# One turn's order and the last turns' weights, gathers and saves rearranged in a fused convolution, attention and expert kernel

**Trace summary.** How to read it: one execution, slowest core, us unless ns; L and a number is a source line. 1 busy time by engine, 2 the same in 40 slices (tenths; PEclk the granted TensorE clock), 3 DMA queues, 4 the chain that set the end, 5 groups by cost and what they waited for, 6 DMA issues and landing times. The chain is left out here.

```text
span 2255.0 us, 33125 instructions
## 1 busy us (share of the span) xinstructions
PE 1833.1 (81%) x9872; PEld 1076.4 (48%) x9872; DVE 1389.9 (62%) x3080; ACT 1224.9 (54%) x2741; POOL 1107.1 (49%) x1035
## 2 busy tenths in 40 slices
PE   4688989899989999999999999989999976544610
PEld 1234444455555555555555555555555545334510
DVE  3345576657776869585959596868776573560024
ACT  2345576566666756575758475657565754232310
POOL 2110122525756657475746464747464764367144
PEclk9899999799989999989999999999997966575555
DMA  4000011234434444354434444444444555446421
GB/s 155 15 17 17 1 44 31 77 91 109 135 104 134 117 116 133 101 138 111 132 106 125 119 124 114 134 112 126 104 123 109 162 133 150 118 109 189 119 62 45
DMA packets 330963, 234.59 MB, mean 104 GB/s; under 512 B 122848, under 2 KB 315232, under 8 KB 330656
## 3 DMA queue, kind: packets, MB, share of 16 engines
q1 hardware_dynamic: 297824, 199.75, 31.9%
q0 software_dynamic: 26624, 26.93, 4.7%
q10 hardware_dynamic: 6336, 5.79, 0.9%
HBM read 169.67 MB, written 62.66 MB: 103 GB/s over the span
## 5 line engine op out<-in xcount | busy, mean ns | idle before, releaser
L1487 PE MATMUL conv_bank<-act,w_hi 128*128 128x512 f16 x2400 | 746.3, 393 | 60.6 <-POOL act L1377 43.9
L1429 POOL DMA_INDIRECT xs_dram<-rows,slot x416 | 477.9, 1149 | 138.9 <-issue 122.7
L1443 POOL DMA_INDIRECT got<-es_dram,slot x416 | 408.1, 981 | 255.3 <-issue 123.9
L1377 POOL TENSOR_TENSOR act<-full,act 128x512 f16<-128x512 f32 x128 | 174.3, 1387 | 678.2 <-ACT act L1103 678.2
L1487 PE MATMUL conv_bank<-act,w_lo 128*128 128x512 f16 x1200 | 469.5, 391 | 0.0
L1487 PEld LDWEIGHTS conv_bank<-act,w_hi 128*128 128x128 f16 x2400 | 236.5, 100 | 371.1 <-issue 109.8
L1239 ACT ACTIVATE xT<-double 128x256 f32<-128x256 f32 x176 | 66.4, 377 | 312.6 <-PE double L1598 237.0
L1487 PEld LDWEIGHTS conv_bank<-act,w_lo 128*128 128x128 f16 x1200 | 119.9, 100 | 155.0 <-issue 17.3
L1587 PE MATMUL double<-xT,expert 64*128 64x128 f32 x1216 | 126.6, 334 | 79.3 <-DVE arena L860 31.4
L1598 PE MATMUL double<-expert,hid 128*128 128x64 f32 x1216 | 182.7, 302 | 4.1 <-ACT hid L1243 4.1
L1598 PEld LDWEIGHTS double<-expert,hid 128*128 128x128 f32 x1216 | 177.3, 224 | 8.0 <-issue 3.9
(11 more groups left out here) (259 smaller groups left out, 3383.3 us busy)
## 6 DMA issues: line engine op xcount, KB each, us to landing
expert<-in_experts SPq DMA_DIRECT2D x596, 128.5 KB
x_tile<-xs_dram SPq DMA_DIRECT2D x176, 128.0 KB
es_dram<-o_tile SPq DMA_DIRECT2D x176, 128.0 KB
x_room<-in_x SPq DMA_DIRECT2D x16, 768.0 KB, 4.5
stream<-tok_dram SPq DMA_DIRECT2D x16, 768.0 KB
tok_dram<-tm SPq DMA_DIRECT2D x16, 576.0 KB
xs_dram<-rows,slot POOLq DMA_INDIRECT x416
got<-es_dram,slot POOLq DMA_INDIRECT x416
```

What stands on the lines that cost most here:

```text
L1377: last = pool.tensor_tensor(halves(k, 1)[:, w], full_of(k)[:, w], halves(k, 0)[:, w], ALU.subtract)
L1429: pool.indirect_dma_start(xs_dram[s.no % XR], bass.IndirectOffsetOnAxis(ap=slot[0:p, s.no % GR, m, col:col + 1], axis=0), rows[0:p, rows_a ...
L1443: pool.indirect_dma_start(got[0:p, col - first, m, :], None, es_dram[s.no % ER][0:s.slots * QR], bass.IndirectOffsetOnAxis(ap=slot[0:p, s. ...
L1487: mm = pe.matmul(dst, wt[k][:, o:o + T], src[:, half, w_in, :, kh:kh + J], start=(n == 0), stop=(n == last_n))
```

**Old kernel.**

| | before |
|---|---|
| median of 3 runs | 2263.46 us (2259.12 to 2264.54) |
| profiled execution | 2256.79 us, span 2255.0 us |
| TensorE matmul busy | 1833.1 us (81%) |
| VectorE busy | 1389.9 us (62%) |
| ScalarE busy | 1224.9 us (54%) |
| GpSimd busy | 1107.1 us (49%) |
| mean granted TensorE clock | 0.849 |

**Task.**

```python
def _L0_attn_ref(x, ...):
    def step(carry, inp):
        M, n, m = carry
        m_next = jnp.maximum(lf + m, li)
        i_s = jnp.exp(li - m_next); f_s = jnp.exp(lf + m - m_next)
        M = f_s[:, :, None] * M + i_s[:, :, None] * (vt[:, :, None] * kt[:, None, :])
        n = f_s * n + i_s * kt
        h = jax.nn.sigmoid(op) * (einsum(M, qt) / jnp.maximum(jnp.abs(sum(n * qt)), 1e-06))
...
def _L0_ffn_ref(x, ...):
    topk_vals, topk_idx = jax.lax.top_k(x @ gate_w + gate_b, 2)
    topk_w = jax.nn.softmax(topk_vals, axis=-1)
    h = jax.nn.relu(jnp.einsum('bsh,ehf->bsef', x, w1) + b1)
    expert_out = jnp.einsum('bsef,efh->bseh', h, w2) + b2
    sel = jnp.take_along_axis(expert_out, topk_idx[:, :, :, None], axis=2)
    y = x + jnp.sum(topk_w[..., None] * sel, axis=2)
    return layernorm(y) * gamma + beta
...
    h = concatenate([_L0_tok_ref(x, ...), txt], axis=1)
    h = h + _L0_attn_ref(_layernorm(h), ...)
    h = h + _L0_ffn_ref(_layernorm(h), ...)
```

**Change tried.** In a turn: step 7 of TensorE goes ahead of the second half of the third convolution's product (and its place in `SEQ`), ScalarE's eviction of it goes between two gates, VectorE's combination goes ahead of the second norm's gains, and the normaliser goes ahead of the biases of place 10. In the late turns: at most one step a place from turn 19 on (three before), weight loads of one slot a place rather than three, begun at place 6, a second gather buffer `got` that lies over the masked scores `st` and is used from turn 20 on, and the save of the last group's rows with the load of its logits issued by ScalarE's queue rather than SyncE's.

```diff
@@ plan
-                for _ in range(3 if t >= NG + 3 else 2 if t >= NG and 6 <= here % PLACES < 9 else 1):
+                for _ in range(2 if NG <= t < NG + 3 and here % PLACES in (6, 8, 9) else 1):
...
-                            open_from[s.no] = t * PLACES + (6 if t < NG + 3 else 3, 12, 12, 14)[gap]
+                            open_from[s.no] = t * PLACES + (6 if t < NG + 3 else 12, 12, 12, 14)[gap]
...
-                        if c and closed_at.get(c - 1, (99, 0)) > (t, gap):
+                        if c not in buffer:
+                            buffer[c] = 1 if (t, gap) >= (NG + 4, 0) and c and buffer[c - 1] == 0 else 0
+                        if any(closed_at.get(z, (99, 0)) > (t, gap) for z in buffer if z < c and buffer[z] == buffer[c]):
                             break
...
-            first = 7 if routed < NG + 2 else 11 if routed < NG + 3 else 0
-            weight = after(None, routed * PLACES + first + (q - seg_of_slot[q].slot0) // 3)
+            weight = after(None, routed * PLACES + (6 if routed < NG + 3 else 0) + q - seg_of_slot[q].slot0)
             if before[q] is not None:
                 weight = max(weight, (out_place[before[q]] + 1, -1))
-            if routed >= NG + 2:
+            if weight[0] >= (NG + 2) * PLACES + 9:
                 act_weights.setdefault(weight[0], []).append(q)
@@ buffers
-        got = sb("got", [128, CH, 2, D_])
+        got = [sb("got", [128, CH, 2, D_])[:, :, :, :],
+               st[:, :, :].rearrange("p b s -> p (b s)")[:, 0:CH * 2 * D_].rearrange("p (c k f) -> p c k f", k=2, f=D_)]
@@ SEQ
-               ("c31", 1, relu_done[3], 2, 2), ("m7",),
+               ("m7",), ("c31", 1, relu_done[3], 2, 2),
@@ SyncE
-                        load_experts(sp, q, range(4 if q < SHARED_SLOT else 2))
+                        load_experts(sp, q, range(2 if q in SHARED else 4))
...
-                if (t, 1) in CLOSE:
+                if (t, 1) in CLOSE and (t, 0) not in CLOSE:
                     load_stream(CLOSE[t, 1])
...
                 if (t, 0) in CLOSE:
                     store_chunk(CLOSE[t, 0])
+                    if (t, 1) in CLOSE:
+                        load_stream(CLOSE[t, 1])
...
-                if on(t - 3):
-                    save(t - 3)
+                if on(t - 3) and t < NG + 2:
+                    save(sp, t - 3)
...
-                    if s.routed - 1 == t:
-                        load_segment(s)
+                    if s.routed - 1 == t and t < NG + 2:
+                        load_segment(sp, s)
@@ VectorE
                 if on(t - 1):
                     norm_shift(2, t - 1)
-                    norm_gains(2, t - 1, norm_lo_ready[0], t + 1 if on(t) else NG)
                 if on(t - 3):
                     combine(t - 3, 0)
                 bias_results(t, 0)
+                if on(t - 1):
+                    norm_gains(2, t - 1, norm_lo_ready[0], t + 1 if on(t) else NG)
...
                     norm_shift(3, t - 1)
+                if on(t - 2):
+                    normalizer(t - 2)
                 bias_results(t, 10)
                 if on(t - 2):
                     mask(t - 2, 2)
-                    normalizer(t - 2)
                     mask(t - 2, 3)
@@ ScalarE
                 if on(t - 2):
                     forget(t - 2)
+                evict(t, 7)
+                if on(t - 2):
                     inputs(t - 2)
                     project(t - 2, "k", "kT", bias_k[:, 0:1], 0.125, keys_ready, token_product_done, t - 1)
...
-                evict(t, 7)
                 if on(t - 3):
                     turned_copy(t - 3)
+                if t == NG + 2:
+                    save(act, NG - 1)
+                    for s in SEGS:
+                        if s.routed - 1 == t:
+                            load_segment(act, s)
@@ GpSimd
-                if lo == first and c:
-                    pool.wait_ge(chunk_added, c)
+                z = max((z for z in range(c) if BUFFER[z] == BUFFER[c]), default=None)
+                if lo == first and z is not None:
+                    pool.wait_ge(chunk_added, z + 1)
+                if lo == first and BUFFER[c]:
+                    pool.wait_ge(filled["hacc"], 2 * NG)
@@ TensorE
...
+                expert_steps(t, 7)
                 if on(t - 1):
                     conv(3, t - 1, 1)
-                expert_steps(t, 7)
```

More of the change, by code:

```diff
@@ L60, in plan @@
     gather_left = {c: hi - lo for c, (_, lo, hi) in enumerate(chunks)}
-    next_q, hid_q, out_q = 0, None, None
+    buffer, next_q, hid_q, out_q = {}, 0, None, None
     seg_scatter, chunk_gather, chunk_close = 0, 0, 0
@@ L132, in plan @@
     step_of = {x: k for k, (_, x, _) in enumerate(steps) if x is not None}
-    moved, act_weights, results, buffer, used_by, before = {}, {}, {}, [], {}, []
+    moved, act_weights, results, which, used_by, before = {}, {}, {}, [], {}, []
     late_slot = next((s.slot0 for s in segs if s.routed >= LATE), NQ)
-    shared_slot = next((s.slot0 for s in segs if s.routed >= NG + 2), NQ)
     for q in range(NQ):
@@ L138, in plan @@
         r = q % WRING if q < late_slot else (WRING + q - late_slot) % (WRING + MORE)
-        buffer.append(r)
+        which.append(r)
         before.append(used_by.get(r))
@@ L162, in plan @@
         results.setdefault(out_place[q], []).append(q)
+    shared = {q for qs in act_weights.values() for q in qs}
     moved = {k: [(kind, q) for _, kind, q in sorted(v)] for k, v in moved.items()}
     places = (at_place, moved, act_weights, results)
-    return segs, chunks, seg_of_slot, steps, places, moves, closes, (buffer, before, shared_slot), open_from, t
+    return segs, chunks, seg_of_slot, steps, places, moves, closes, (which, before, shared), buffer, open_from, t
 WRING, MORE = 4, 8
@@ L276, in build @@
         QR = 4 * 128
-        SEGS, CHUNKS, SEG_OF, STEPS, AT, MOVES, CLOSE, (WHICH, BEFORE, SHARED_SLOT), OPEN_FROM, TURNS = plan(SIZES, NG)
+        SEGS, CHUNKS, SEG_OF, STEPS, AT, MOVES, CLOSE, (WHICH, BEFORE, SHARED), BUFFER, OPEN_FROM, TURNS = plan(SIZES, NG)
         STEPS_AT, MOVED_AT, ACT_WEIGHTS_AT, RESULTS_AT = AT
@@ L374, in build @@
         expert_result_stored = [sem(f"expert_result_stored{k}") for k in range(ORING)]
-        chunk_gathered = sem("chunk_gathered")
+        chunk_gathered = [sem(f"chunk_gathered{k}") for k in range(2)]
         chunk_added = sem("chunk_added")
@@ L509, in gathered @@
         def gathered(c):
-            return 32 * sum(hi - lo for _, lo, hi in CHUNKS[:c + 1])
+            return 32 * sum(CHUNKS[z][2] - CHUNKS[z][1] for z in range(c + 1) if BUFFER[z] == BUFFER[c])
         def pieces(s, lo, hi):
@@ L557, in load_experts, with save, load_segment @@
                 eng.dma_start(experts[r][:, n, :], a["experts"][bass.ds(e * 128, 128)]).then_inc(expert_loaded[r], 16)
+        def save(eng, g):
+            eng.wait_ge(token_rows_copied, 2 * g + 2)
+            eng.wait_ge(logits_ready, g + 1)
+            rows_ = tok_dram[g * GB:g * GB + GB].rearrange("b t f -> t b f")
+            eng.dma_start(rows_[0:128], tm0[:, :, :]).then_inc(tokens_saved, 16)
+            eng.dma_start(rows_[128:S], tm1[0:T2, :, :]).then_inc(tokens_saved, 16)
+        def load_segment(eng, s):
+            eng.wait_ge(tokens_saved, 32 * (s.last + 1))
+            wait(eng, slots_made, 2 * s.no)
+            for p, lo, hi in pieces(s, 0, s.width):
+                eng.dma_start(wide[0][0:p, lo * E:hi * E].rearrange("p (t e) -> p t e", e=E),
+                              token_rows(tok_rows, s, p, lo, hi)[:, :, 128:144]).then_inc(logits_loaded, 16)
         @block.sync
@@ L598, in text @@
                 sp.dma_start(A[tokens_of(g)][:, :, T:S], a["txt"][g]).then_inc(text_loaded, 16)
[L600 to L612, removed]
             def load_rows(s):
@@ L955, in close_first @@
                 n = hi - lo
-                g, y, square, m = got[:, 0:n], stream[:, 0:n, 0:D_], y_square[:, 0:n], y_mean[:, 0:n]
-                dve.wait_ge(chunk_gathered, gathered(c_))
+                g, y, square, m = got[BUFFER[c_]][:, 0:n], stream[:, 0:n, 0:D_], y_square[:, 0:n], y_mean[:, 0:n]
+                dve.wait_ge(chunk_gathered[BUFFER[c_]], gathered(c_))
                 c.link(dve.tensor_tensor(g, g, gate[:, s.no % GR, lo:hi, :].unsqueeze(3).to_broadcast([128, n, 2, D_]), ALU.mult))
@@ L1387, in _ @@
             pool.memset(rank_mask[:, :, :], 1.0)
-            pool.memset(got[:, :, :, :], 0.0)
+            pool.memset(got[0], 0.0)
+            pool.memset(st[:, :, :], 0.0)
             pool.memset(stream[:, :, :], 0.0)
@@ L1442, in gather @@
                     for m in range(2):
-                        pool.indirect_dma_start(got[0:p, col - first, m, :], None, es_dram[s.no % ER][0:s.slots * QR],
-                                                bass.IndirectOffsetOnAxis(ap=slot[0:p, s.no % GR, m, col:col + 1], axis=0)).then_inc(chunk_gathered, 16)
```

(2 more changed lines are left out.)

**Forecast.** TensorE was taken to set the pace until turn 15, and a chain of gathers and additions the tail. 2263.5 - 26 (turns) - 53 (tail) = 2184 us, stated as 2190 us, range 2155 to 2225.

**Effect.** The kernel now needs 5.1% less time.

| | before | after |
|---|---|---|
| median | 2264.0 us (4 runs) | 2148.15 us (4 runs, 2139.2 to 2156.11) |
| ratio | 1 | 0.9491, 95% interval 0.9443 to 0.9539 |
| profiled execution, span | 2256.79 us, 2255.0 us | 2156.11 us, 2154.4 us |
| TensorE matmul busy | 1833.1 us (81%) | 1801.7 us (84%) |
| VectorE, ScalarE, GpSimd busy | 62%, 54%, 49% | 65%, 57%, 53% |

A forecast was written before the change was run, and what follows sets the result against it.

The forecast's parts named there:

- 2 us of 6.7 over 13 turns, 26 us: In the turns: of 6.7 us a turn of three TensorE waits, 2 us won back over 13 turns, 26 us.
- New waits: In the turns: the other engines give part of the 6.7 us a turn back as new waits; 2 us counted as gain.
- the way to slower: Step 7 waits for its bank, 4 us more a turn in 13 turns (52 us): about 2276 us; chance of slower 0.04.
- The second buffer lets chunk 14 be gathered beside the last steps, so one round leaves the end: In the tail: with the second buffer, one round of gathers and addition, 39.5 us, no longer stands at the end.
- So I add only 14 us to the 39.5: 53 us: Tail gain: 39.5 us for one round, plus 14 us of the up to 50 us from earlier last steps.
- the first number: In the tail: the 14 us added, kept small partly because chunk 14's close, 13 us, precedes the last result's bias.
- hold the end: In the tail: GpSimd sets the end, gathers of chunks 13, 14 and 15 nearly back to back, some 32 us each.
- up to 50 us: In the late turns: spreading the weight loads brings the last steps forward by up to 50 us.

**Why the prediction was wrong.**

The forecast was 2190 us, from 2155 to 2225; the time was 2148.15 us. The direction was right, the gain of 116 us was more than half as large again as the forecast 74 us, and both of its reasons failed in part.

**The main causes of the measured outcome are two.** In each turn, VectorE's combination ahead of the norm's gains removes a 3.1 us idle gap of TensorE, and with it the 7 to 10 us at the half clock (granted 0.5, 1.2 GHz) that followed that gap: with this move alone the kernel took 2186.03 us against 2260.37 (ratio 0.967), turns of 111.0 us against 117.4, with 8.3 us at the half clock against 17.8. In the late turns, one expert step a place in place of three puts chunk 13's close (the addition of its gathered results, which frees the gather buffer) among the last steps, so that chunk 14's gathers run beside them: alone it took 2203.42 us (ratio 0.975).

**"2 us of 6.7 over 13 turns, 26 us"** is the term that was mis-sized, and its reason was wrong. It took the turn for a sum of TensorE's waits (6.7 us) of which some would be won back. With the four moves inside a turn alone the kernel took 2201.16 us against 2259.11, 58 us and not 26. With 58 in place of 26 the forecast's sum would have given 2152.5 us. The waits of TensorE did not shrink at all, 68.8 us in 1,000 against 68.0; the turn became 5.3 us shorter, of which TensorE's busy time is 5.0 us (109.7 to 104.7). If a microsecond at the half clock loses half a microsecond of work, the 17.8 - 8.7 = 9.1 us less of it are worth 4.6 us, nearly all of that. The forecast quoted a granted clock of 0.92 and took it as given.

That the gaps bring the half clock, and not the other way round, a kernel with two gaps filled shows: gaps of 2.3 and 3.1 us a turn were covered with repeated matmuls, no work was saved and some 4.8 us a turn were added, and the kernel still became faster, 2240.95 against 2259.11 us, with 8.3 us at the half clock in a turn. The Trainium skill (TensorE: Matmul & The Clock Gate, section "HAM oscillation — how this bites in real kernels") tells of a matmul kernel in which a DMA wait of 3 to 5 us between bursts of matmuls sets TensorE back to its lower clock every time. The trace of the kernel before agrees, with a granted clock of 0.53 in the 9 us behind the gap of 3.1 us.

**New waits did come, as forecast.** The expert step of place 7 ahead of the convolution exchanged a wait of 19.8 us in 1,000 for the eviction against one of 21.0 us for the forget gate's reader, the mechanism that the forecast named as the way to slower, at 2.4 us a turn in place of the eviction's wait and not 4 us on top. The wait of the scores for VectorE's masks grew from 15.5 to 43.9 us: what TensorE gains elsewhere is partly waited out there. With all four moves the ratio was 0.9749, with the combination alone 0.967, so the other three and the new places of the double steps seem to cost some 0.8%. Which of them does, was not tried.

**"The second buffer lets chunk 14 be gathered beside the last steps, so one round leaves the end"** named the right gain, a round of 39.5 us or more, and the wrong cause. The forecast spoke of spreading the weight loads and gave the spreading of the steps no term. It is the steps' places that decide where VectorE, which runs its list in order, comes to chunk 13's close. Before, all steps of the last two segments stood in turn 19 and that close in turn 20: its gathers had been issued by 2093.9 us, but it began 0.3 us after the start of the last bias, at 2154.7 us. Spread out, the last segment's steps stand in turn 20 on both sides of it. With that alone the part behind the last norm fell from 440.2 to 386.1 us, with all late changes to 380.7. The buffer is no part of it: without it the changed kernel took 2129.85 us, 0.7% less than with it and not 39.5 us more.

**"So I add only 14 us to the 39.5: 53 us"** came close to the 55.5 us of the trace, partly by luck. The last result's bias comes 11.8 us sooner behind the last norm (327.8 us and not 339.6), and from it to the end it takes 56.9 us and not 100.6, 43.7 us less. The reason for the first number held: chunk 14's close does stand ahead of the last result's bias, which comes 13.5 us behind the one before it and only 2.2 us without the second buffer, so some 11 us are lost. That is also why the second buffer costs time, since only with it is that close planned ahead of the last result. But GpSimd did not hold the end: it issued chunk 14's gathers right behind chunk 13's and then stood idle for 21.9 us until the last result had been stored. And the "up to 50 us" by which the last steps were to come forward were 25.9 us even without the second buffer (313.7 us behind the last norm and not 339.6).

What stays open: why the other moves cost 0.8%. The turns of the two profiled executions differ by 1.1 us (112.1 against 111.0), with TensorE without a matmul for 7.4 us a turn against 5.6, and the wait for the masks is 42.4 against 23.9 us in 1,000. But their spans are alike (2191.3 and 2191.4 us), since in the trace the kernel with all four regains as much between the last load of the input and the last norm. The one with all four is the fastest of its four executions and the one with the combination alone the slowest of its own.

**What to carry to other kernels.**

Look at a gap of TensorE together with the granted clock of the 10 us behind it: a gap of 2 to 3.1 us cost here its own length and, by the 3.4 to 10.2 us at the half clock behind it, up to some 5 us more. Three waits a turn turned into two of the same total gave 58 us here, and a table of waits does not show it. Where engines run their lists in order, the place of an item among the others is a dependency like a semaphore: ask what stands ahead of the first item that frees a buffer, before adding a buffer. And try the parts of a change one by one: here one of four moves gave as much alone as with its companions or more, and the changed kernel was no slower without its second buffer.

**What the runs showed of the hardware that was not expected.**

The time at the half clock did not follow TensorE's busy share, which was 93% of each of two turns before (110.6 of 118.7 us) and 93% after (105.2 of 112.7 us), while the granted clock went from 0.91 to 0.94 and 0.97. It went with the gaps. Over nine turns of the kernel before, each of the 24 gaps of 2.0 to 3.1 us was followed by 3.4 to 10.2 us at the half clock, 17.8 us a turn together (18.2 in the two other kernels without the moves inside a turn). With fewer gaps it was less, but not in proportion: 8.3 to 11.4 us with one and a half to two gaps a turn, and 8.3 us with one of 5.4 us, in the filled kernel.

Nor does each gap bring it: in the kernel after, five of the nine gaps of 2.1 to 2.4 us ahead of the expert step of place 7 were followed by none. And part of it differs between executions: the changed kernel with and without its second buffer, whose turns are the same up to the late ones, had 11.4 and 8.7 us of it a turn in its profiled executions.
